# First expert's weights: cast and subtraction moved from the stretch behind attention into the last attention chunk, the subtraction onto GpSimd

## The chip, the cores and the metric

One Trainium2 chip, one core. The metric is the device time of one execution in microseconds; the median of the runs counts. The profiler records one execution.

## What is computed

A layer-norm and cross attention (2 batches of 1024 tokens, width 256, 16 heads, a context of 154 rows with a mask, a softmax with one added zero logit), then a layer-norm and a mixture of 8 experts, of which each token uses one. Cut to what matters here:

```python
x = x + attention(layernorm(x), ctx, mask)        # Wq, Wkv, Wproj, bproj
logits = layernorm(x) @ router_w.T                # chosen expert and its probability
buf[e, pos] = tokens of expert e, at most C = 384
h  = gelu(einsum('ecd,edf->ecf', buf, w1) + b1)   # d = 256, f = 1024
eo = einsum('ecf,efd->ecd', h, w2) + b2
y  = eo[chosen_e, pos] * (chosen_p * kept)
```

## The kernel before

Attention goes in four chunks of 512 tokens, `mix_steps(c)` for c = 0 to 3. Each has 20 steps: a step makes one block of scores on TensorE (`scores`, lines 848 to 855) into one of two PSUM banks, and ScalarE takes its exponential (`exponentials`, line 1134) into one of ten slots. `values` (lines 874, 879) sums slots against the values in three batches for each half of the chunk; in the last chunk they stand at steps 4, 8, 10, 16, 19 and 19. VectorE divides (`divide`, lines 1360, 1362). The rest of the chunk before is woven in by step: `fold` (projection, line 903 on TensorE, 1369 to 1373 on VectorE), `std` (GpSimd, 663 and 665), `xn2` (VectorE, 1381), `nT` (TensorE's turn of xn2, 886), `logits`, `pick`, and the routing: `place` (a prefix count on TensorE at 959, and a chain of small VectorE operations, 1459 to 1482) and `slot` (973).

Every engine runs the same list of steps in its own order and skips those that are not its own, so an engine's queue holds what the list says, one thing behind another, with semaphores between the engines. In the last chunk (c = 3) folds of chunk 2 stand at steps 1, 3, 4 and 5, std behind the last fold, xn2 from step 9 on, each turn one step later and ahead of the values batch of its step, the places of chunks 0, 1 and 2 at steps 3, 6 and 18.

After chunk 3 comes the stage "split" and then the "tail": folds and routing of chunk 3, `fill` (the token lists, line 1489 on), and the expert loop. GpSimd gathers each expert's rows by three indirect DMAs (line 705), and VectorE normalises them (1543 for expert 0, 1551 for the others).

Float32 matmuls of the experts are done as three products of parts: every weight and every activation is split into a high part (a cast to fp32r on ScalarE, `high1`, `high2`) and a low part (the original less the high part, `low1`, `low2`). w1 of an expert is [128, 2, 1024], w2 is [128, 8, 256]: 2048 columns each. In the loop ScalarE makes both high parts of the next expert, VectorE w1's low part in four quarters (1506) between its own steps, GpSimd w2's low part in one piece (698). For expert 0 it is done ahead of the loop: ScalarE casts both in the stage "split" (1196, 1197), VectorE makes w1's low quarters right behind `fill`, and w2's low part (1510) behind the first expert's turned rows. SP loads the third expert's w1 and w2 (497, 501) once w1's quarters and w2's low part of expert 0 are there; b2's load stands ahead of them and waits for the first expert's gathers.

The split weights share SBUF with tiles of attention (the scope `attention` is closed before they are allocated), so they may be written only when the tiles below are done with. Before, the four parts of expert 0 lie on `qs0` and `qs1`, of which `qs1` is read until the last scores of chunk 3.

Of the kernel before, what the change touches and what calls it, by code (L numbers as in the profile page):

```python
# [5 lines left out]
F32 = mybir.dt.float32  # L6
F32R = mybir.dt.float32r
# [3 lines left out]
ALU = mybir.AluOpType  # L11
# [42 lines left out]
MAX_AT = 17  # L54
TURN_AT = 18
PLACE_AT, SLOT_AT = (3, 6, 18), (6, 11, 19)


def mix_steps(c):


    steps = []
    last = c == 3
    for i in range(2 * UN + 1):
        if i < 2 * UN:
            steps.append(("scores", c, i))
        if not last:
            steps += [("scan", c + 1, n) for n in range(TT * AU) if SCANS_AT[c > 0][n] == i]
        if c:
            steps += [("divide", c - 1, (1, t)) for t in range(0 if last else sum(EARLY_DIVIDES), TT) if LAST_DIVIDE_AT[last][t] == i]  # L70
            steps += [("fold", c - 1, t) for t in range(TT) if FOLD_AT[last][t] == i]
            if FOLD_AT[last][-1] == i:
                steps.append(("std", c - 1, None))
            steps += route_steps(c - 1, i - ROUTE_AT[last])
        steps += [("values", c, divmod(n, 3)) for n in range(6) if VALUES_AT[last][n] == i]
        steps += [("divide", c, (0, t)) for t in range(TT) if DIVIDE_AT[last][t] == i]
        if last:
            steps += [("place", k, 0) for k in range(3) if PLACE_AT[k] == i]
            steps += [("slot", k, 0) for k in range(3) if SLOT_AT[k] == i]
        if c == 0 and i == KEYS_AT:  # L80
            steps.append(("keys", 1, 0))
        if c == 0 and i == 2 * UN:
            steps.append(("spread", 1, 0))
        if c < 2 and i == 2 * UN:
            steps += [("divide", c, (1, t)) for t in range(EARLY_DIVIDES[0])]
        if c < 2 and i == STATS_AT[c]:
            steps.append(("stats", c + 2, 0))
        if c < 2 and i == NORM_AT[c]:
            steps.append(("norm", c + 2, 0))
        if not last and i == MAX_AT:  # L90
            steps.append(("max", c + 1, 0))
        if c < 2 and i == TURN_AT:
            steps.append(("turn", c + 2, 0))
        if c < 2 and i == PROJ_AT:
            steps.append(("proj", c + 2, 0))
        if c < 2 and i == MASK_AT:
            steps.append(("mask", c + 2, 0))
    if c < 2:
        steps += [("divide", c, (1, t)) for t in range(EARLY_DIVIDES[0], sum(EARLY_DIVIDES))]
    return steps  # L100
# [109 lines left out]
def build(nc, x, ctx, mask, wq, wkv, wproj, bproj, router, w1, b1, w2, b2, out):  # L210
# [41 lines left out]
    with ExitStack() as stack:  # L252
# [28 lines left out]

        attention = ExitStack()
        sa = make(attention)
        qs = [sa(f"qs{i}", [P, G, CH], F32R) for i in range(2)]
        ks_main = [sa(f"ks_main{b}", [P, G, 2, P], F32R) for b in range(B)]
        ks_rest = [sa(f"ks_rest{b}", [P, G, P], F32R) for b in range(B)]
        kd_hi = sa("kd_hi", [P, KC, HH, MP], F32R)
        pt = sa("pt", [P, UN, CH])
        identb = sa("identb", [P, P], BF16)
        onesb = sa("onesb", [P, P], BF16)  # L290
# [264 lines left out]
        def _(pool):  # L555
# [102 lines left out]
            def std_x1(c, t):  # L658
# [5 lines left out]
                steps.settle()  # L664
                p.tensor_tensor(xr[:, sl, D + 1], var2[:, first_:last_], neghalf[:, first_:last_], ALU.pow).then_inc(rstd_made, last_ - first_)

            def run(list_):
                for step, c, i in list_:
                    if step == "stats":
                        stats_(c)  # L670
                    if step == "norm":
                        norm(c)
                    if step == "std":
                        std_x1(c, i)

            make_consts()
            zero_keys(0)
# [390 lines left out]
        def _(act):  # L1068
# [53 lines left out]
            def maxima(c):  # L1122
                ps = full(("max", c))
                if c:
                    act.wait_ge(l_max[(c - 1) % 2], 32 * ((c - 1) // 2 + 1))
                a.activation(nmT[:, :], ps[0:H, :], ACT.Copy, scale=-1.0).then_inc(small_act, 1)

            def exponentials(c, i):
                n = 2 * UN * c + i
                hf, u = divmod(n, UN)  # L1130
                act.wait_ge(st_full, n + 1)
                if hf:
                    act.wait_ge(pv_done, 3 * (hf - 1) + pv_batch_of(u) + 1)
                a.activation(pt[:, n % UN, :], st_bank[n % 2][:, :], ACT.Exp, scale=SCALE).then_inc(exp_done, 1)  # L1134
# [11 lines left out]
            def run(steps):  # L1146
                for step, c, i in steps:
# [18 lines left out]
                        likely(c)  # L1166
                    if step == "max":
                        maxima(c)

            def zero_maxima(i):  # L1170

# [4 lines left out]
            for stage, c in STAGES:  # L1176
                if stage == "turn":
                    turned_x(c)
                if stage == "proj":
                    proj(c)  # L1180
                    if c == 0:
                        zero_maxima(1)
                if stage == "keys":
                    keys(c)
                if stage == "mask":
                    turn_mask(c)
                if stage == "scan":
                    run(scan_steps())
                if stage == "mix":
                    run(mix_steps(c))  # L1190
                if stage == "split":
                    act.wait_ge(l_w1[0], 16)
                    act.wait_ge(l_w2[0], 16)
                    act.wait_ge(st_full, 2 * UN * NCH)
                    act.wait_ge(pv_done, 3 * 2 * NCH)
                    a.activation(w1_hi[0][:, :, :], w1_sb[0][:, :, :], ACT.Copy).then_inc(w1hi_made, 1)
                    a.activation(w2_hi[0][:, :, :], w2_sb[0][:, :, :], ACT.Copy).then_inc(w2hi_made, 1)
                if stage == "tail":
                    run(tail_steps(c))
                    a.activation(warm[:, :], neghalf[:, 0:1], ACT.Gelu)  # L1200
# [25 lines left out]
            def gelus(e, width):  # L1226
                for f in range(FC):
# [3 lines left out]
                    b_ = b1T[:, bass.ds(e * FC + f, 1)] if not isinstance(e, int) else b1T[:, e * FC + f:e * FC + f + 1]  # L1231
                    a.activation(h32[:, f % 2, 0:width], h_bank[f % 4][:, 0:width], ACT.Gelu, bias=b_)  # L1232
                    a.activation(h_hi[:, f, 0:width], h_bank[f % 4][:, 0:width], ACT.Gelu, bias=b_).then_inc(h_made, 1)  # L1233

            def high1(s):
                a.activation(w1_hi[s][:, :, :], w1_sb[s][:, :, :], ACT.Copy).then_inc(w1hi_made, 1)

            def high2(s):
                a.activation(w2_hi[s][:, :, :], w2_sb[s][:, :, :], ACT.Copy).then_inc(w2hi_made, 1)  # L1239

            act.sem_inc(h_made, 4)
            act.wait_ge(tok_made, 1)
# [13 lines left out]
        def _(dve):  # L1256
# [248 lines left out]
                fs = slice(quarter * (F // 4), (quarter + 1) * (F // 4))  # L1505
                v.tensor_tensor(w1_lo[s][:, :, fs], w1_sb[s][:, :, fs], w1_hi[s][:, :, fs].bitcast(F32), ALU.subtract).then_inc(w1lo_made, 1)

            def low2(s, n):
                dve.wait_ge(w2hi_made, n)
                v.tensor_tensor(w2_lo[s][:, :, :], w2_sb[s][:, :, :], w2_hi[s][:, :, :].bitcast(F32), ALU.subtract).then_inc(w2lo_made, 1)  # L1510

            for t in v_main + v_rest:
                ins = v.memset(t[:], 0.0)
            ins.then_inc(values_zeroed, 1)
            for stage, c in STAGES:
# [14 lines left out]
                    run(tail_steps(c))  # L1530
                if stage == "tail":
                    fill()
                    for quarter in range(4):
                        low1(0, 1, quarter)

            def at(t, e, j):

# [57 lines left out]
            dve.wait_ge(tok_made, 1)  # L1595
            normalise_first()
            turned(0, 0)
            low2(0, 1)
            dve.wait_ge(l_b2, 16)
            with dve.Fori(0, E // 2 - 1) as it:  # L1600
                expert(it, 0, 2)
# [29 lines left out]
```

## Time and profile before

| | |
|---|---|
| median of 3 runs | 375.47 us (375.43 to 378.79) |
| span of the profiled execution | 376.1 us |
| TensorE matmul busy | 309.0 us (82%) |
| TensorE weight load busy | 208.8 us (56%) |
| VectorE busy | 276.1 us (73%) |
| ScalarE busy | 174.0 us (46%) |
| GpSimd busy | 139.2 us (37%) |
| moved by DMA | 43.75 MB |

Names in the profile: PE is TensorE's matmuls, PEld its weight loads, DVE VectorE, ACT ScalarE, POOL GpSimd, SP the engine that issues the loads; a q behind a name is that engine's sequencer. L1360 is a line of the kernel. A row of the timeline gives start, duration, engine, line, operation, output and inputs, how many were merged (x4), and in brackets the idle time of the engine before it and what ended it. Chunk 3 runs from about 169 to 199 us, the tail from 199 to 220, the expert loop from 232 on.

### The profile page before, as it was taken

How to read it: one execution, taken by the hardware profiler on the slowest of the kernel's cores; microseconds unless marked ns; L12 is line 12 of the kernel's file. 1: busy time of each engine (PE TensorE's matmuls, PEld its weight loads, DVE VectorE, ACT ScalarE, POOL GpSimd, SP SyncE). 2: the span in 40 equal slices, each digit the busy share in tenths (PEclk: the TensorE clock that was granted, in tenths of full speed). 3: DMA queues.
4: the chain of work that ended last, by engine and by line, in shares of the span. 5: the costliest groups of instructions: out<-in, count | busy, mean ns of one | idle time of the engine just before them, and what ended most of it. 6: DMA issues, size and time to landing. Idle time of an engine off the chain costs nothing.

```text
span 376.1 us, 6200 instructions
## 1 busy us (share of the span) xinstructions
PE 309.0 (82%) x1947; PEld 208.8 (56%) x1947; DVE 276.1 (73%) x622; ACT 174.0 (46%) x309; POOL 139.2 (37%) x160
## 2 busy tenths in 40 slices
PE   3898799999999999989996704787889879999760
PEld 2454234346355453625442604686879878998750
DVE  5879485778895596949778564578787887879961
ACT  5363233434255323523554221574666758685640
POOL 7899016000230010000101148047656583848343
PEclk9999899999999999999999555999999999999996
DMA  8738691024702280030036037735443745431000
GB/s 220 235 87 219 201 272 63 1 64 142 166 3 95 88 201 14 1 119 0 2 112 224 2 127 186 266 113 162 140 157 124 223 154 149 157 102 35 2 16 11
DMA packets 33069, 43.75 MB, mean 116 GB/s; under 512 B 6267, under 2 KB 24183, under 8 KB 32913
## 3 DMA queue, kind: packets, MB, share of 16 engines
q1 hardware_dynamic: 30737, 38.26, 34.2%
q0 software_dynamic: 2304, 5.14, 5.2%
q8 instruction: 15, 0.25, 0.3%
q14 instruction: 13, 0.11, 0.1%
HBM read 32.24 MB, written 12.22 MB: 118 GB/s over the span
## 4 chain that ended last, share of the span: by engine, by line
PE 43%; DVE 16%; issue 16%; DMA 8%; ACT 6%; SPq 3%; POOL 2%; PEld 2%; PEldq 1%; DVEq 1%; ACTq 1%; POOLq 0%
PE bank L874 7%; PE bank L1024 4%; PE bank L848 4%; PE bank L879 4%; DVE rz L1360 4%; PE bank L903 3%; ACT h_hi L1233 3%; PE bank L851 3%; PE bank L811 3%; PE bank L812 3%; DMA qs<-q_dram 2%; ACT h L1232 2%; DMA xg<-rows,tok_load 2%; PE bank L1012 2%; PE bank L855 2%
## 5 line engine op out<-in xcount | busy, mean ns | idle before, releaser
L1134 ACT ACTIVATE pt<-bank 128x512 f32<-128x512 f32 x80 | 47.0, 598 | 70.3 <-PE bank L851 56.8
L1338 DVE TENSOR_REDUCE mx<-bank 128x4 f32<-128x512 f32 x64 | 42.1, 683 | 14.1 <-PE bank L812 12.9
L1232 ACT ACTIVATE h<-bank,b1T 128x256 f32<-128x256 f32 (+1 forms) x64 | 33.4, 521 | 36.6 <-PE bank L1012 22.2
L663 POOL TENSOR_SCALAR var<-xr 128x1 f32<-128x1 f32 (+1 forms) x7 | 1.8, 261 | 130.3 <-DVE xr L1373 130.3
L698 POOL TENSOR_TENSOR w_lo<-w_sb,w_hi 128x2048 fp32r<-128x2048 f32 x7 | 32.2, 4593 | 44.8 <-ACT w_hi L1239 44.8
L1012 PE MATMUL bank<-gT_hi,w_hi 128*128 128x256 f32 (+1 forms) x128 | 30.6, 322 | 19.0 <-ACT h_hi L1233 11.5
L1360 DVE RECIPROCAL rz<-bank 128x128 f32<-128x128 f32 x32 | 30.4, 949 | 18.2 <-PE bank L879 18.1
L1024 PE MATMUL bank<-w_hi,h_hi 128*128 128x256 f32 x136 | 40.1, 295 | 0.9 <-DVE h_lo L1584 0.5
L1577 DVE SCALAR_TENSOR_TENSOR xg<-y,xg 128x256 f32 (+1 forms) x24 | 37.1, 1546 | 3.2 <-DVE y L1573 2.1
L1024 PE MATMUL bank<-w_lo,h_hi 128*128 128x256 f32 x136 | 38.4, 282 | 0.0
L1024 PE MATMUL bank<-w_hi,h_lo 128*128 128x256 f32 x136 | 38.4, 282 | 0.0
L851 PE MATMUL bank<-qs,ks_main 128*128 128x512 f32 x64 | 37.1, 589 | 0.0
L1584 DVE TENSOR_TENSOR h_lo<-h,h_hi 128x256 fp32r<-128x256 f32 (+1 forms) x64 | 29.6, 473 | 9.6 <-ACT h_hi L1233 8.4
L812 PE MATMUL bank<-kd_hi,q_hi 128*128 128x512 f32 x64 | 36.3, 600 | 0.0
L705 POOL DMA_INDIRECT xg<-rows,tok_load x24 | 30.2, 1256 | 16.5 <-DVE tok_load L1489 9.5
L848 PE MATMUL bank<-maskT,identb 128*128 128x512 bf16 x80 | 31.1, 389 | 4.3 <-DMA qs<-q_dram 2.6
L1012 PEld LDWEIGHTS bank<-gT_hi,w_hi 128*128 128x128 f32 x128 | 21.5, 196 | 21.9 <-ACT h_hi L1233 13.1
L1233 ACT ACTIVATE h_hi<-bank,b1T 128x256 fp32r<-128x256 f32 (+1 forms) x64 | 33.3, 521 | 0.0
L718 POOL DMA_INDIRECT out_dram<-xg,tok_store x24 | 25.4, 1060 | 10.4 <-DVE xg L1577 6.5
L1012 PE MATMUL bank<-gT_hi,w_lo 128*128 128x256 f32 (+1 forms) x128 | 29.0, 308 | 0.0
L1012 PE MATMUL bank<-gT_lo,w_hi 128*128 128x256 f32 (+1 forms) x128 | 28.9, 308 | 0.0
L1024 PEld LDWEIGHTS bank<-w_hi,h_hi 128*128 128x128 f32 x136 | 25.6, 189 | 2.9 <-DVE h_lo L1584 2.7
(177 smaller groups left out, 686.9 us busy)
## 6 DMA issues: line engine op xcount, KB each, us to landing
w_sb<-in_L_ffn_w_dram SPq DMA_DIRECT2D x16, 1024.0 KB, 5.6
qs<-q_dram SPq DMA_DIRECT2D x12, 512.0 KB, 7.0
rows<-xr SPq DMA_DIRECT2D x4, 520.0 KB, 3.2
xr<-in_x_dram SPq DMA_DIRECT2D x4, 512.0 KB, 6.1
q_dram<-q_hi SPq DMA_DIRECT2D x4, 512.0 KB, 2.9
q_dram<-q_lo SPq DMA_DIRECT2D x4, 512.0 KB, 3.6
out_dram<-xr SPq DMA_DIRECT2D x4, 512.0 KB, 4.3
b_sb<-in_L_ffn_b_dram SPq DMA_DIRECT2D x1, 1024.0 KB, 6.8
```

Source lines behind the costliest of these rows:

```text
L698: p.tensor_tensor(w2_lo[e % 2][:, :, :], w2_sb[e % 2][:, :, :], w2_hi[e % 2][:, :, :].bitcast(F32), ALU.subtract).then_inc(w2lo_made, 1)
L812: ins = mm(ps[:, :], q_hi[c % 2][:, half, tok_], kd_hi[:, half, 4 * h4:4 * h4 + 4, 0:P], start=False, stop=True)
L848: mm(ps[:, :], identb[:, :], maskT[c % 2][:, 0 if a is not None else 1, :], start=True, stop=False)
L851: ins = mm(ps[:, :], ks_main[b][:, g, a, :], qs[c % 2][:, g, :], start=False, stop=True)
L1012: ins = mm(ps[:, 0:width], w_[s][:, k, chunk], g_[:, s, k, 0:width], start=(n == 0), stop=(n == 3 * KC - 1))
L1024: ins = mm(ps[:, 0:D], h_[:, f, tile_], w_[s][:, f, :], start=(n == 0), stop=(n == 3 * FC - 1))
L1134: a.activation(pt[:, n % UN, :], st_bank[n % 2][:, :], ACT.Exp, scale=SCALE).then_inc(exp_done, 1)
L1232: a.activation(h32[:, f % 2, 0:width], h_bank[f % 4][:, 0:width], ACT.Gelu, bias=b_)
L1233: a.activation(h_hi[:, f, 0:width], h_bank[f % 4][:, 0:width], ACT.Gelu, bias=b_).then_inc(h_made, 1)
L1338: v.tensor_reduce(mx[:, t, 4 * u:4 * u + 4], scan_bank(c, n)[:, :].rearrange("p (h m) -> p h m", h=4), AX_X, ALU.max).then_inc(scan_read, 1)
L1360: steps.up(v.reciprocal(rz[:, toks], z_bank[:, toks]))
L1577: v.scalar_tensor_tensor(out=r[:, 0, 0:D], in0=y1[:, j, :], scalar=r[:, 0, D + 2:D + 3], in1=r[:, 0, 0:D], op0=ALU.mult, op1=ALU.add).then ...
```

## The change

The casts move into chunk 3: `high1` behind step 2's exponential, `high2` behind step 5's. The low parts, eight pieces of 128 x 512, go to GpSimd, one in each of the steps 3 to 10. VectorE's quarters behind `fill` and its w2 low part ahead of the loop are gone. The attention tiles are allocated in another order, so that the first expert's parts lie on `qs0` (w1's), `ks_main0` (w2's high part) and `kd_hi` (w2's low part), which are free in chunk 3: the first cast waits for the scores of chunk 2, the first w2 low piece for the last scan.

```diff
+HIGH_AT = (2, 5)
+LOW_AT = (3, 4, 5, 6, 7, 8, 9, 10)
...
         if last:
...
+            steps += [("high", c, k) for k in range(2) if HIGH_AT[k] == i]
+            steps += [("low", c, n) for n in range(8) if LOW_AT[n] == i]
...
-        qs = [sa(f"qs{i}", [P, G, CH], F32R) for i in range(2)]
-        ks_main = [sa(f"ks_main{b}", [P, G, 2, P], F32R) for b in range(B)]
-        ks_rest = [sa(f"ks_rest{b}", [P, G, P], F32R) for b in range(B)]
-        kd_hi = sa("kd_hi", [P, KC, HH, MP], F32R)
+        qs, ks_main, ks_rest = [], [], []
+        for b in range(B):
+            qs.append(sa(f"qs{b}", [P, G, CH], F32R))
+            ks_main.append(sa(f"ks_main{b}", [P, G, 2, P], F32R))
+            if b == 0:
+                kd_hi = sa("kd_hi", [P, KC, HH, MP], F32R)
+            ks_rest.append(sa(f"ks_rest{b}", [P, G, P], F32R))
...
+            def low(n):
+
+                if n == 0:
+                    pool.wait_ge(w1hi_made, 1)
+                if n == 4:
+                    pool.wait_ge(w2hi_made, 1)
+                    pool.wait_ge(scan_full, TT * AU * NCH)
+                fs, ds = slice(n * (F // 4), (n + 1) * (F // 4)), slice((n - 4) * (FC // 4), (n - 3) * (FC // 4))
+                if n < 4:
+                    p.tensor_tensor(w1_lo[0][:, :, fs], w1_sb[0][:, :, fs], w1_hi[0][:, :, fs].bitcast(F32),
+                                    ALU.subtract).then_inc(w1lo_made, 1)
+                else:
+                    ins = p.tensor_tensor(w2_lo[0][:, ds, :], w2_sb[0][:, ds, :], w2_hi[0][:, ds, :].bitcast(F32), ALU.subtract)
+                if n == 7:
+                    ins.then_inc(w2lo_made, 1)
...
+                    if step == "high" and i == 0:
+                        act.wait_ge(l_w1[0], 16)
+                        act.wait_ge(st_full, 2 * UN * c)
+                        high1(0)
+                    if step == "high" and i == 1:
+                        act.wait_ge(l_w2[0], 16)
+                        high2(0)
...
-                if stage == "split":
-                    act.wait_ge(l_w1[0], 16)
-                    act.wait_ge(l_w2[0], 16)
-                    act.wait_ge(st_full, 2 * UN * NCH)
-                    act.wait_ge(pv_done, 3 * 2 * NCH)
-                    a.activation(w1_hi[0][:, :, :], w1_sb[0][:, :, :], ACT.Copy).then_inc(w1hi_made, 1)
-                    a.activation(w2_hi[0][:, :, :], w2_sb[0][:, :, :], ACT.Copy).then_inc(w2hi_made, 1)
...
                     fill()
-                    for quarter in range(4):
-                        low1(0, 1, quarter)
...
             turned(0, 0)
-            low2(0, 1)
             dve.wait_ge(l_b2, 16)
```

## Rows read from the trace of the kernel before

**Rows 1.** The page: TensorE's granted clock in 40 slices, and the chain's shares.
```profile
PEclk9999899999999999999999555999999999999996
...
PE 43%; DVE 16%; issue 16%; DMA 8%; ACT 6%; SPq 3%; POOL 2%; PEld 2%; PEldq 1%; DVEq 1%; ACTq 1%; POOLq 0%
```

**Rows 2.** Timeline of ScalarE behind chunk 3 (columns: section on the profile).
```profile
199.15 1.91 ACT L1196 ACTIVATE w_hi<-w_sb 128x2048 fp32r<-128x2048 f32 x1 [3.08 <-PE bank L879]
...
205.76 0.38 ACT L1140 ACTIVATE xn2T<-bank 128x256 f32<-128x256 f32 x1 [2.90 <-PE bank L886]
```

**Rows 3.** Timeline of GpSimd at the first gathers.
```profile
220.60 3.46 POOL L705 DMA_INDIRECT xg<-rows,tok_load  x1 [9.48 <-DVE tok_load L1489]
224.37 1.00 POOL L705 DMA_INDIRECT xg<-rows,tok_load  x1 [0.30 <-issue]
...
232.26 2.21 POOL L705 DMA_INDIRECT xg<-rows,tok_load  x1 [0.30 <-issue]
```

**Rows 4.** Timeline of VectorE over the same stretch.
```profile
220.41 2.48 DVE L1506 TENSOR_TENSOR w_lo<-w_sb,w_hi 128x512 fp32r<-128x512 f32 x4
...
231.32 2.28 DVE L1510 TENSOR_TENSOR w_lo<-w_sb,w_hi 128x2048 fp32r<-128x2048 f32 x1
238.07 1.06 DVE L1551 TENSOR_SCALAR gn<-xg 128x256 f32 x3 [4.47 <-DMA xg<-rows,tok_load]
```

**Rows 5.** Waits of SP's queue: who for whom, total us, times, longest.
```profile
SPq L501 <- DVE w_lo L1510: 3.0, 1, 3.0
```

**Rows 6.** Timeline of ScalarE in chunk 3.
```profile
171.43 1.08 ACT L1134 ACTIVATE pt<-bank 128x512 f32<-128x512 f32 x2 [0.69 <-PE bank L851]
...
177.41 0.60 ACT L1134 ACTIVATE pt<-bank 128x512 f32<-128x512 f32 x1 [3.19 <-PE bank L851]
```

**Rows 7.** Timeline of TensorE in chunk 3.
```profile
174.90 1.06 PE L874 MATMUL bank<-pt,v_main 128*32 128x512 f32 x8
...
178.53 0.19 PE L959 MATMUL bank<-onehot,trib 128*128 128x32 bf16 x1
...
179.37 0.39 PE L848 MATMUL bank<-maskT,identb 128*128 128x512 bf16 x1
...
183.25 0.44 PE L886 MATMUL bank<-ident,xn 128*128 128x128 f32 x2
183.62 1.06 PE L879 MATMUL bank<-pt,v_rest 128*32 128x512 f32 x8
```

**Rows 8.** Groups of GpSimd by line and form: busy us, mean ns, idle before.
```profile
L698 POOL TENSOR_TENSOR w_lo<-w_sb,w_hi 128x2048 fp32r<-128x2048 f32 x7 | 32.2, 4593 | 44.8 <-ACT w_hi L1239 44.8
...
L653 POOL TENSOR_TENSOR xr<-xr,bp_sb 128x256 f32<-128x256 f32 x16 | 11.3, 738 | 4.9 <-DVE xn L1282 4.9
```

**Rows 9.** Timelines of GpSimd and of VectorE in the expert loop.
```profile
249.69 4.57 POOL L698 TENSOR_TENSOR w_lo<-w_sb,w_hi 128x2048 fp32r<-128x2048 f32 x1 [13.91 <-ACT w_hi L1239]
...
250.60 3.94 DVE L1577 SCALAR_TENSOR_TENSOR xg<-y,xg 128x256 f32 x1 [0.19 <-DVE y L1573]
```

**Rows 10.** Line 1577 alone: shortest, median and longest ns, first and last start.
```profile
L1577 DVE SCALAR_TENSOR_TENSOR xg<-y,xg x24: 484/486/4748, 247.2 to 367.4; 128x256 f32 x18, 128x256 f32<-128x256 f32 x6
```

**Rows 11.** Timeline of VectorE in chunk 3.
```profile
174.40 0.18 DVE L1461 TENSOR_TENSOR ebs<-ebase,onehot 128x32 f32<-128x32 f32 x1
...
177.51 0.42 DVE L1369 TENSOR_TENSOR xr<-bank,xr 128x256 f32<-128x256 f32 x1
...
181.36 0.69 DVE L1476 TENSOR_TENSOR negm<-lane,pos 128x512 bf16<-128x512 f32 x1
...
182.79 0.74 DVE L1381 TENSOR_SCALAR xn<-xr 128x256 f32<-128x256 f32 x2
185.61 0.96 DVE L1360 RECIPROCAL rz<-bank 128x128 f32<-128x128 f32 x1 [2.09 <-PE bank L879]
```

**Rows 12.** Timeline of GpSimd in chunk 3.
```profile
180.06 1.03 POOL L665 TENSOR_TENSOR xr<-var,neghalf 128x4 f32<-128x4 f32 x1
```

**Rows 13.** Busy us of each engine from 232 to 236, then the granted clock.
```profile
232.00:236.00 4.00, 3.75 (x17) 3.75 (x18) 1.60 (x1) 1.54 (x4) 3.21 (x2) 0.50 0.96 302
```

More of the change, by code:

```diff
@@ L674, in run @@
                         std_x1(c, i)
+                    if step == "low":
+                        low(i)
             make_consts()
@@ L1126, in maxima, with high1, high2 @@
                 a.activation(nmT[:, :], ps[0:H, :], ACT.Copy, scale=-1.0).then_inc(small_act, 1)
+            def high1(s):
+                a.activation(w1_hi[s][:, :, :], w1_sb[s][:, :, :], ACT.Copy).then_inc(w1hi_made, 1)
+            def high2(s):
+                a.activation(w2_hi[s][:, :, :], w2_sb[s][:, :, :], ACT.Copy).then_inc(w2hi_made, 1)
             def exponentials(c, i):
@@ L1233, in gelus @@
                     a.activation(h_hi[:, f, 0:width], h_bank[f % 4][:, 0:width], ACT.Gelu, bias=b_).then_inc(h_made, 1)
[L1235 to L1239, printed above, removed]
             act.sem_inc(h_made, 4)
@@ L1506, in low1 @@
                 v.tensor_tensor(w1_lo[s][:, :, fs], w1_sb[s][:, :, fs], w1_hi[s][:, :, fs].bitcast(F32), ALU.subtract).then_inc(w1lo_made, 1)
-            def low2(s, n):
-                dve.wait_ge(w2hi_made, n)
-                v.tensor_tensor(w2_lo[s][:, :, :], w2_sb[s][:, :, :], w2_hi[s][:, :, :].bitcast(F32), ALU.subtract).then_inc(w2lo_made, 1)
             for t in v_main + v_rest:
```

## The prediction

> **What bounds the kernel now.** I read the page first. TensorE makes up 43% of the chain that ended last, VectorE 16%, and TensorE's clock is at half speed (1.2 instead of 2.4 GHz) in slices 23 to 25, 207 to 235 us [rows 1]; so the kernel is an attention part ahead of that gap, a serial stretch (last folds, routing, first gather), and the expert loop behind it. The change touches the last attention chunk (steps 0 to 19 of chunk 3, 169 to 199 us) and the serial stretch. The chain of waits, read over these two places, says what sets the end: in chunk 3 TensorE's matmuls with VectorE pieces between them, and in the serial stretch VectorE, then GpSimd issuing the gather of the first expert's rows, then the gather's landing. Then I read the timelines of each engine over those two places.
>
> In the serial stretch ScalarE's two casts of the first expert's weights (lines 1196, 1197) run from 199.15 and its next work, at 205.76, waits for TensorE [rows 2]: hidden. VectorE's four w1_lo quarters run 220.41 to 222.89, and its next job is the first landed tile, which can't come before the gather's issue ends at 224.06 [rows 3]; its w2_lo runs 231.32 to 233.60, and VectorE then idles 4.47 us until the second expert's rows have landed [rows 4]. So by VectorE's own queue all of the removed work is off the path. But the gather issues on GpSimd tell more: one issue takes about 1.00 us, the first took 3.46, and it began inside the four quarters and ended 1.17 us behind their end; the eighth took 2.21, began under w2_lo (231.32 to 233.60) and ended 0.87 behind it. GpSimd seems to be held off while VectorE does these subtractions. The first issue is on the path: all later gathers, the turn, the first expert's matmuls follow it.
>
> **What is removed.** Without the quarters the first issue should take its 1.00 us: up to 3.46 - 1.00 = 2.46 us earlier; of the 1.17 behind VectorE's end, some 0.2 us more than the 0.87 of the other case may be its own cost as the first. I take 2.3; the lower end is 0, if all of the length is the first call's own. Everything behind (the third landing, the load of b2 that waits for it, the second expert's gathers, which follow each other at 1.3 us) moves with it. The removed w2_lo (2.28 us) has the wait of 4.47 us as cover: 0. One thing is lost there: SP's load of the third expert's w2 waited 3.0 us for w2_lo [rows 5] and now goes out at once behind its w1, so that three megabytes rather than two are queued while the second expert's last gather is on the wires; that landing is what VectorE waits for at 238.07. The queue was already full with b2 and w1 until then, so I take 0; if w2 takes a third of the traffic for those 3.0 us it is some 0.9 us late.
>
> **What ScalarE gets.** high1 (1.91 us, [rows 2]) comes behind exponential 2, so exponential 3 starts about 173.9 and not 171.9 (the row of two at 171.43, [rows 6]) and ends at 174.5. The first that needs it is the values batch of step 4 at 174.90 [rows 7]: hidden with 0.4 us to spare. high2 comes behind exponential 5 (177.41 to 178.0) and ends at 179.9; exponential 6 starts only there and ends at 180.5. The scores of step 8 need it, and stood at 179.37: 1.1 us late, on a TensorE without idle time there. The cover of this is only whatever makes TensorE late anyway, below.
>
> **What GpSimd gets.** Eight subtractions of 128x512. A 128x2048 one takes 4.593 us and a 128x256 addition 0.738 [rows 8]: 2.15 ns a column, so 0.738 + 256 x 2.15 ns = 1.29 us each, 10.3 in all. GpSimd itself has the room (it is idle for most of chunk 3). The question is VectorE. While GpSimd made a w2_lo (249.69 to 254.26), VectorE's 128x256 operation with two SBUF inputs, began at 250.60 and took 3.94: it ended only 0.28 us after GpSimd [rows 9]. Over the 24 of its kind the median is 0.486 and the longest 4.748 [rows 10], and the long ones lie beside a GpSimd subtraction, expert after expert. So I take it that a GpSimd subtraction of weights holds off every VectorE operation that has two SBUF inputs (and, with less evidence, tensor_scalar out of SBUF), and the other way about.
>
> In chunk 3 VectorE has exactly such work: place(k) is a chain of them, and xn2 (line 1381) another, and VectorE is busy without a break up to 183.5 [rows 11]. Step by step:
> - low 0 starts when high1 is done, about 173.95, and ends 175.25. VectorE comes to ebs (two SBUF inputs) at 174.40: 0.85 late. low 1 follows in the gap between two dependent operations and holds the next one for some 1.15 more. From there VectorE is 2.0 us late. Its fold at 177.51 frees the bank that TensorE's place at 178.53 wants [rows 7, 11], 0.6 us of slack: TensorE 1.4 late. The 1.1 of high2 falls inside this.
> - The std step of chunk 2 stands ahead of low 2 in GpSimd's queue, so low 2 starts when the power at 180.06 (1.03 us, [rows 12]) is done, about 2.0 later than before: 183.1. VectorE is then in the second place, before its psel (181.36 before, 183.4 now). I expect one GpSimd piece to slip in at each gap between dependent operations, three in all: ahead of psel, ahead of the products of line 1481, and ahead of xn2. Each holds VectorE for about 1.29 - 0.1 = 1.2 us, so 3.5.
> - So xn2 of the first tile is 2.0 + 3.5 = 5.5 us late. TensorE's turn of it (183.25, right behind its making) stands in order ahead of the last values batch of the half (183.62) [rows 7], and everything of the chunk queues behind: 5.5 on the path. TensorE had no idle time to speak of from there to 199, so nothing is won back. The last three pieces fall mostly into VectorE's wait for that batch (2.09 us long before 185.61, [rows 11]); I add 0.3 for one that catches the third xn2.
>
> Bounds of this step: 0, if VectorE were never held (then 1.1 from ScalarE remains); 3.2, if small operations of four elements pass, as they did beside the power at 180.06, and only psel and the wider ones are held; 6.7 with a fourth piece ahead of the last jslot; 10.3 less the first free parts, about 9, if GpSimd's pieces leave no gap for VectorE.
>
> A rule of the Trainium skill bears on both halves. SBUF — State Buffer, Who interferes with whom, has VectorE and GpSimd share one read and write port pair, locked for a whole instruction, and says that a VectorE instruction with two SBUF inputs contends with a GpSimd one that reads SBUF. The 3.94 us of [rows 9] agrees. The same section adds, as an inference, that tensor_tensor does not stall the writing of DMA descriptors, since it takes only the read side; by that rule the first issue's 3.46 us is its own, the tail wins 0, and the sum would be 2.3 us worse. The eighth issue's 2.21 us under w2_lo [rows 3] speaks against it.
>
> **Sum.** Against the profiled span of 376.1: + 5.5 + 0.3 (chunk 3 later) - 2.3 (first gather) + 0 (third w2) = + 3.5, 379.6 us. The median of the runs is 375.47, 0.6 below that span, so 379.0. A measurement here can tell about 1% (3.75 us) from no change.
>
> **Rivals.**
> - Not held, faster. VectorE slips through between GpSimd's pieces or its late work has cover: what remains is ScalarE's 1.1 and the gather's - 2.3, so - 1.2, 374.3. For it: the small products beside the power at 180.06 were not held. Against it: every two-input operation under a weight subtraction was held. It decides from a chunk delay below 2.3 us. Chance 0.14.
> - Partly held: the 3.2 of the lower bound, less 2.3: + 0.9, 376.4 (range 375.5 to 377.5). Chance 0.17.
> - Forecast, 5.5 to 6.7 in the chunk: 378 to 380.5. Chance 0.41.
> - GpSimd's pieces run on without a gap (as VectorE's four quarters did, which let no gather issue in): 9 - 2.3 = + 6.7, 382.2. A TensorE idle for over 4 us might also lose its clock, as in the serial stretch [rows 1]; it came back only after some 4 us of matmuls at half speed in the expert stage [rows 13]: 2 us more, 384. Chance 0.15.
> - The first issue is long of itself: chunk 5.8, tail 0: + 5.8, 381.3. Chance 0.13.
>
> **How the numbers follow.** The likeliest is the forecast, 379.0. Leaving out the best half of the first rival and the worst of the fourth gives 374.4 to 383.5. Faster than 371.7 would need more than the whole gain of the gather: 0.03. Above 379.2 lie nearly half of the forecast and the last two rivals: 0.44. The rest is within 1%: 0.53.
>
> **What would show it.** In the profile after: GpSimd subtractions of 128x512 near 1.29 us, two at 174 and six from 183; VectorE operations in place and xn2 stretched to over 1 us; TensorE idle ahead of the turn of line 886, released by xn; the chunk's end at 205 rather than 199; the first gather issue at about 1.0 to 1.2 us; the second expert's landing no later than 8 us from its issue. The prediction is wrong if VectorE's operations in chunk 3 keep their lengths, if TensorE's idle time there stays below 2 us, or if the first gather issue stays at 3.4.

## The result, and the profile after it

The changed kernel took 383.67 us (median of 4 runs, 382.75 to 385.50), the kernel before, timed beside it, 375.45 (4 runs, 374.17 to 378.79): ratio 1.0203, 95% interval 1.0162 to 1.0245. The changed kernel was timed twice more in the experiments, 380.96 and 381.39, with ratios 1.0115 (1.0058 to 1.0172) and 1.0166 (1.0128 to 1.0204). It is slower by one to two per cent. (The medians are of all executions; the ratios leave out those more than 1.5% above the fastest of their kernel.) I had said 379.0, between 374.4 and 383.5, with "within 1%" a little likelier than "slower".

The profiled execution has a span of 381.8 us and was timed at 383.65. Before the profiled span was 376.1, and the same 1.85 us outside the span make that an execution of some 378, 2.5 above the median. Its surplus is in one place: from 40 to 45 us its TensorE clock was 0.71 of full speed, in the one after 1.00. So I compare stretches with each other, never times since the span's start. The anchor is the start of the third fold of chunk 3, a matmul group ahead of every wait that the change adds to TensorE: it starts 7.42 us behind the last values batch of chunk 2 both before and after. It began at 173.86 before and 171.88 after. The end of the chunk is its last slot matmul. First before, on TensorE:

```profile
173.86 1.10 PE L903 MATMUL bank<-wp_sb,att 128*128 128x256 f32 x4 [0.28 <-DVE xr L1369]
...
186.52 0.35 PE L973 MATMUL bank<-negm 128*128 128x24 bf16 x8
...
198.93 0.36 PE L973 MATMUL bank<-negm 128*128 128x24 bf16 x8
```

And after (timeline of TensorE; lines are 25 higher), answering to [rows 7]:

```profile
171.88 1.10 PE L928 MATMUL bank<-wp_sb,att 128*128 128x256 f32 x4 [0.28 <-DVE xr L1394]
...
177.31 0.18 PE L984 MATMUL bank<-onehot,trib 128*128 128x32 bf16 x1 [0.62 <-DVE xr L1394]
...
187.25 0.69 PE L911 MATMUL bank<-ident,xn 128*128 128x128 f32 x2 [4.92 <-DVE xn L1406]
187.86 1.94 PE L904 MATMUL bank<-pt,v_rest 128*32 128x512 f32 x8
...
193.04 0.35 PE L998 MATMUL bank<-negm 128*128 128x24 bf16 x8
...
205.02 0.36 PE L998 MATMUL bank<-negm 128*128 128x24 bf16 x8
```

From anchor to last slot it was 25.07 us before (198.93 - 173.86) and is 33.14 now (205.02 - 171.88): + 8.07. The turn of xn2 (line 911) came 9.39 behind the anchor and now 15.37: + 5.98, with two new waits for VectorE, 0.62 ahead of the place and 4.92 ahead of the turn. From the turn to the second slot it was 3.27 (186.52 - 183.25) and is now 5.79: + 2.52. The values batch in it takes 1.94 where it took 1.06. The granted clock says why (windows: stretch, its length, busy us and instructions of each engine, then TensorE's granted clock, DMA share, GB/s):

```profile
180.00:186.00 6.00, 2.33 (x16) 0.73 (x9) 5.78 (x9) 1.08 (x2) 6.00 (x6) 0.98 0.00 0
186.00:192.00 6.00, 4.75 (x20) 1.36 (x21) 2.85 (x3) 0.38 (x1) 2.31 (x2) 0.50 0.00 0
```

TensorE did 2.33 us of work in the six before 186 and got half its clock (1.2 GHz) for the six behind. The rest of the chunk won 0.43 back. What made the turn late is on GpSimd and VectorE, answering to [rows 11]. GpSimd:

```profile
171.87 2.51 POOL L683 TENSOR_TENSOR w_lo<-w_sb,w_hi 128x512 fp32r<-128x512 f32 x2 [32.67 <-ACT w_hi L1154]
...
180.30 2.51 POOL L683 TENSOR_TENSOR w_lo<-w_sb,w_hi 128x512 fp32r<-128x512 f32 x2
182.77 5.54 POOL L686 TENSOR_TENSOR w_lo<-w_sb,w_hi 128x512 fp32r<-128x512 f32 x4
```

VectorE in the same stretches:

```profile
172.23 0.18 DVE L1398 BATCH_NORM_AGGREGATE xr<-stats 128x2 f32<-128x6 f32 x1
...
172.42 0.77 DVE L1486 TENSOR_TENSOR ebs<-ebase,onehot 128x32 f32<-128x32 f32 x1
...
173.60 0.94 DVE L1494 TENSOR_SCALAR over<-pos 128x4 f32<-128x4 f32 x3
...
178.83 0.18 DVE L1486 TENSOR_TENSOR ebs<-ebase,onehot 128x32 f32<-128x32 f32 x1
...
179.43 0.31 DVE L1494 TENSOR_SCALAR over<-pos 128x4 f32<-128x4 f32 x3
...
180.31 1.28 DVE L1497 TENSOR_TENSOR jslot<-jslot,over 128x4 f32<-128x4 f32 x1
181.51 0.15 DVE L1498 SCALAR_TENSOR_TENSOR pos<-over,pos 128x4 f32<-128x4 f32 x1
181.70 1.66 DVE L1501 TENSOR_TENSOR negm<-lane,pos 128x512 bf16<-128x512 f32 x1
183.28 1.31 DVE L1503 TENSOR_TENSOR negm<-lane,jslot 128x96 bf16<-128x96 f32 x1
184.63 1.13 DVE L1506 TENSOR_SCALAR negm<-negm,part 128x96 bf16<-128x96 bf16 x1
185.68 0.25 DVE L1507 TENSOR_TENSOR negm<-negm,tilefirst 128x96 bf16<-128x96 bf16 x1
186.04 2.43 DVE L1406 TENSOR_SCALAR xn<-xr 128x256 f32<-128x256 f32 x2
```

A piece takes 1.25 us (2.51 / 2). In the second place nearly every VectorE operation beside the pieces is held for about the length of one: a four-element one (line 1497) takes 1.28 instead of 0.16, psel (line 1501) 1.66 instead of 0.69. Two slip through between pieces, at 181.51 and 185.68. ebs (line 1486) and the three tensor_scalar of the first place, at 172.42 and 173.60, were held too; in the second place, beside no piece, they take 0.18 and 0.31. The batch-norm aggregation at 172.23 starts inside the first piece and takes 0.18 us, as beside no piece, although it reads SBUF.

Behind the chunk, the first and the eighth gather issue on GpSimd, answering to [rows 3]:

```profile
226.58 1.31 POOL L730 DMA_INDIRECT xg<-rows,tok_load  x1 [9.51 <-DVE tok_load L1514]
...
237.35 1.00 POOL L730 DMA_INDIRECT xg<-rows,tok_load  x1 [0.30 <-issue]
```

and their landings on VectorE, answering to [rows 4]:

```profile
233.16 0.41 DVE L1562 TENSOR_SCALAR gn<-xg 128x256 f32<-128x256 f32 x1 [1.26 <-DMA xg<-rows,tok_load]
...
241.62 1.06 DVE L1570 TENSOR_SCALAR gn<-xg 128x256 f32 x3 [6.43 <-DMA xg<-rows,tok_load]
```

The first issue fell from 3.46 to 1.31 us. From its start to the third landed tile it is 6.58 us (233.16 - 226.58) against 8.77 (229.37 - 220.60): - 2.19. The eighth issue, at 237.35, fell too, from 2.21 to 1.00 us, since w2's low part no longer lies beside it. From the third tile to the second expert's tiles it is 8.46 (8.70 before). In the profiles of the experiments without w2's low part on VectorE the same stretch is 8.27 once and 7.33 to 7.75 otherwise, so this part of the gather gains as well, and the third w2, which now goes out early, shows no net cost.

| stretch | before | after | difference |
|---|---|---|---|
| start to anchor (untouched) | 173.86 | 171.88 | - 1.98 |
| anchor to last slot of the chunk | 25.07 | 33.14 | + 8.07 |
| last slot to first gather issue | 21.67 | 21.56 | - 0.11 |
| issue to third landing | 8.77 | 6.58 | - 2.19 |
| to the second expert's landing | 8.70 | 8.46 | - 0.24 |
| from there to the end | 138.03 | 140.18 | + 2.15 |
| span | 376.1 | 381.8 | + 5.7 |

The last + 2.15 belongs to this execution rather than to the change. Its clock fell in two stretches of the loop:

```profile
250.00:268.00 18.00, 14.42 (x97) 14.01 (x95) 13.51 (x23) 10.73 (x20) 11.02 (x7) 0.81 0.53 151
358.00:364.00 6.00, 4.47 (x25) 4.48 (x26) 5.93 (x6) 3.59 (x6) 4.00 (x1) 0.72 0.01 3
```

Both were at 1.00 before, and in the two later profiles of the changed kernel this last stretch is 137.95 and 137.93.

### The profile page after: what moved, and what is told of

The parts are those of the page before. It is cut to its first block, busy times and chain, and to the rows that moved or that the text cites. A ratio compares the mean times of both kernels' runs of the same rounds, so it can differ in the third digit from the quotient of the medians.

```text
span 381.8 us, 6188 instructions
## 1 busy us (share of the span) xinstructions
PE 313.8 (82%) x1932; PEld 212.8 (56%) x1947; DVE 278.5 (73%) x617; ACT 173.7 (45%) x309; POOL 145.8 (38%) x168
## 4 chain that ended last, share of the span: by engine, by line
PE 40%; DVE 20%; issue 16%; DMA 7%; ACT 5%; PEld 3%; SPq 2%; POOL 2%; PEldq 1%; DVEq 1%; ACTq 0%; POOLq 0%
PE bank L899 6%; PE bank L1049 4%; PE bank L904 4%; DVE rz L1385 4%; PE bank L876 3%; PE bank L873 3%; PE bank L928 3%; ACT h_hi L1264 3%; PE bank L836 2%; PE bank L837 2%; PEld bank L1049 2%; DMA qs<-q_dram 2%; PE bank L1037 2%; DMA xg<-rows,tok_load 2%; ACT h L1263 2%
## 5 line engine op out<-in xcount | busy, mean ns | idle before, releaser
L1037 PE MATMUL bank<-gT_hi,w_hi 128*128 128x256 f32 (+1 forms) x128 | 31.6, 330 | 17.2 <-ACT h_hi L1264 9.6
L837 PE MATMUL bank<-kd_hi,q_hi 128*128 128x512 f32 x64 | 35.2, 583 | 0.0
L1037 PEld LDWEIGHTS bank<-gT_hi,w_hi 128*128 128x128 f32 x128 | 22.6, 207 | 20.1 <-ACT h_hi L1264 11.3
L730 POOL DMA_INDIRECT xg<-rows,tok_load x24 | 25.8, 1074 | 16.5 <-DVE tok_load L1514 9.5
L1037 PE MATMUL bank<-gT_hi,w_lo 128*128 128x256 f32 (+1 forms) x128 | 30.2, 320 | 0.0
L1037 PE MATMUL bank<-gT_lo,w_hi 128*128 128x256 f32 (+1 forms) x128 | 30.1, 319 | 0.0
L1049 PEld LDWEIGHTS bank<-w_hi,h_hi 128*128 128x128 f32 x136 | 26.4, 194 | 2.6 <-DVE h_lo L1603 2.4
L873 PE MATMUL bank<-maskT,identb 128*128 128x512 bf16 x65 | 25.2, 388 | 1.7 <-issue 1.5
```

The costliest lines, as they stand in the source:

```text
L837: ins = mm(ps[:, :], q_hi[c % 2][:, half, tok_], kd_hi[:, half, 4 * h4:4 * h4 + 4, 0:P], start=False, stop=True)
L873: mm(ps[:, :], identb[:, :], maskT[c % 2][:, 0 if a is not None else 1, :], start=True, stop=False)
L1037: ins = mm(ps[:, 0:width], w_[s][:, k, chunk], g_[:, s, k, 0:width], start=(n == 0), stop=(n == 3 * KC - 1))
L1049: ins = mm(ps[:, 0:D], h_[:, f, tile_], w_[s][:, f, :], start=(n == 0), stop=(n == 3 * FC - 1))
```

## The experiments

The first four ran beside one series of the kernel before (median 376.50), the next four beside a second (376.06), the last two beside a third (375.15). "Tail" is anchor to last slot, 25.07 us before. The anchor starts 7.42 or 7.43 us behind the last values batch of chunk 2 in all of them.

**The low parts wait until the chunk's xn2 rows are made.** This takes GpSimd's pieces away from place and xn2 and leaves the rest.

```diff
-LOW_AT = (3, 4, 5, 6, 7, 8, 9, 10)
+LOW_AT = (12,) * 8
...
                 if n == 0:
                     pool.wait_ge(w1hi_made, 1)
+                    pool.wait_ge(xn2_made, 3 * TT)
```

> The changed kernel, but GpSimd's eight subtractions wait until VectorE has made the fourth xn2 of chunk 2; everything else as changed. Theory (the two engines hold each other off, and that is what made chunk 3 longer): TensorE's idle time ahead of the turn of xn (4.92 us in the changed kernel) is gone, its clock stays at full speed through chunk 3, chunk 3 (first fold to last slot) takes 29 to 30.5 us rather than 37.1, and the first gather issue stays near 1.3 us, so 373 to 375 us in all. Rival (ScalarE's casts in chunk 3, or the other order of the tiles, cost the time): 380 us or more, as chunk 3 keeps its 37 us.

Measured 377.48, ratio 1.0027 (0.9990 to 1.0065): not the 373 to 375 that I expected, since the new place of the pieces isn't free. The tail is 28.35: 4.8 us of the 8.07 went with the place of the pieces alone, and what remains is the casts and the routing work on which the pieces now lie. GpSimd, then VectorE, in this kernel:

```profile
190.12 4.98 POOL L684 TENSOR_TENSOR w_lo<-w_sb,w_hi 128x512 fp32r<-128x512 f32 x4 [8.76 <-DVE xn L1407]
```

```profile
191.16 0.95 DVE L1386 RECIPROCAL rz<-bank 128x128 f32<-128x128 f32 x1
192.14 0.29 DVE L1388 TENSOR_TENSOR att<-bank,rz 128x128 f32<-128x128 f32 x1
...
192.83 1.09 DVE L1424 TENSOR_TENSOR below<-lg,lmax 128x32 f32<-128x32 f32 x1
193.95 1.20 DVE L1431 SCALAR_TENSOR_TENSOR rank<-below,first 128x32 f32<-128x32 f32 x1
195.19 0.19 DVE L1434 TENSOR_REDUCE best<-rank 128x4 f32<-128x32 f32 x1
```

This sorts the operations. Beside the pieces a reciprocal out of a PSUM bank (0.95), a product with one operand in a bank (0.29) and a reduction (0.19) keep their lengths. The two with both inputs in SBUF (lines 1424 and 1431) go from 0.19 to over 1 us.

**The casts alone.** High parts in chunk 3, low parts on VectorE in their old places.

```diff
-LOW_AT = (3, 4, 5, 6, 7, 8, 9, 10)
+LOW_AT = (99,) * 8
...
+                    for quarter in range(4):
+                        low1(0, 1, quarter)
...
+            low2(0, 1)
```

> ScalarE's casts in chunk 3 and the tiles in the new order as changed, but the low parts made by VectorE in the old places (quarters behind the token lists, w2's ahead of the loop). Theory: only the 1.1 us of the second cast's delay can show: 375.5 to 376.6 us, first gather issue again 3.4 us. Rival (ScalarE is the cost): 380 us or more.

Measured 376.78, ratio 1.0000 (0.9964 to 1.0035). The tail is 25.98, so the casts cost 0.9 us. They do it where I had put it, at the scores that wait for exponential 6:

```profile
178.16 0.39 PE L873 MATMUL bank<-maskT,identb 128*128 128x512 bf16 x1 [0.88 <-ACT pt L1165]
```

The first gather issue is back at 3.44. So the gain there belongs to the low parts' leaving VectorE and not to the casts.

**Late low parts, and casts in wider gaps.** As the first, with the casts in steps 4 and 8.

```diff
-HIGH_AT = (2, 5)
+HIGH_AT = (4, 8)
```

> As e1_late, with ScalarE's casts behind the exponentials of steps 4 and 8, where it idled 3.2 and 2.05 us before, rather than 2 and 5. Theory: no exponential is late, so this is the same as e1_late or up to 1 us less: 373 to 374 us. Rival (casts are hidden in either place): no difference from e1_late.

Measured 377.10, ratio 1.0031 (0.9986 to 1.0075), where I expected 373 to 374. The tail is 27.44 against 28.35: 0.9 less, the casts' price a second time; the medians (377.10 and 377.48) can't tell the two apart. The other 2.37 are the held routing operations of the first experiment.

**Four subtractions put back on VectorE at the gather.** The changed kernel, with four of the same form where the quarters stood, into a buffer that is filled later anyway.

```diff
+                    for quarter in range(4):
+                        fs = slice(quarter * (F // 4), (quarter + 1) * (F // 4))
+                        hi = w1_hi[0][:, :, fs].bitcast(F32)
+                        v.tensor_tensor(w1_lo[1][:, :, fs], hi, hi, ALU.subtract)
```

> The changed kernel with four VectorE subtractions of 128x512 with two SBUF inputs put back behind the token lists (their result is thrown away). Theory (VectorE's subtractions hold the gather's issue off): the first issue goes from 1.31 back to about 3.4 us and the whole is 2.2 us longer than the changed kernel, 385.9 us. Rival (the descriptors are not stalled by such an operation, the first issue was long for another reason): issue stays at 1.3 us, 383.7 us.

Measured 384.59, ratio 1.0215 (1.0155 to 1.0276). The first issue, on GpSimd:

```profile
228.07 3.44 POOL L730 DMA_INDIRECT xg<-rows,tok_load  x1 [9.51 <-DVE tok_load L1514]
```

From issue to third landing it is 9.06 again (6.58 without). Their results go nowhere that matters, so it is their presence on VectorE that costs: the first issue isn't long of itself. The eighth issue, with nothing of w2 beside it, keeps 1.00 us here, and in the casts-alone kernel, where w2's low part is on VectorE, it takes 2.21: each subtraction holds the issue that it lies beside and no other. The changed kernel wasn't timed in this series; against its medians elsewhere (380.96 to 383.67) this one is 0.9 to 3.6 slower, so the price of 2.2 us is read from the stretches alone.

**Both casts and all pieces earlier, under waits of VectorE.** high2 and the w2 pieces go ahead of the maxima of chunk 2, high1 and the w1 pieces ahead of chunk 3's first step.

```diff
+    if last:
+        steps.append(("high", c, 0))
+        steps += [("low", c, n) for n in range(4)]
...
+        if c == 2 and i == MAX_AT:
+            steps.append(("high", c, 1))
+            steps += [("low", c, n) for n in range(4, 8)]
...
-            steps += [("high", c, k) for k in range(2) if HIGH_AT[k] == i]
-            steps += [("low", c, n) for n in range(8) if LOW_AT[n] == i]
```

> The changed kernel with its steps put where nobody wants the engines: ScalarE's cast of w2 in step 17 of chunk 2 ahead of the maxima (it idled 2.2 us there before), GpSimd's four w2 pieces right behind it, the cast of w1 ahead of chunk 3's first exponential (5.1 us idle before) and the four w1 pieces behind that; so the eight pieces run from about 162 to 172 us, where VectorE waits or divides out of PSUM. Theory (only VectorE operations with two SBUF inputs or out of SBUF are held, and only while a piece runs): chunk 3 from the third fold to the last slot takes 25.1 us as before the change (33.1 changed), the gather's 2.2 us stay won, 374.3 us on a chip where the kernel before takes 376.5. Rival (GpSimd's subtractions cost whatever they lie beside, or the tiles' order costs): 1 to 6 us over that.

Measured 373.56 (12 runs), ratio 0.9914 (0.9883 to 0.9945): faster than both kernels. GpSimd and VectorE:

```profile
160.32 5.01 POOL L690 TENSOR_TENSOR w_lo<-w_sb,w_hi 128x512 fp32r<-128x512 f32 x4 [21.06 <-ACT w_hi L1161]
165.30 4.95 POOL L687 TENSOR_TENSOR w_lo<-w_sb,w_hi 128x512 fp32r<-128x512 f32 x4
...
218.72 1.31 POOL L734 DMA_INDIRECT xg<-rows,tok_load  x1 [9.49 <-DVE tok_load L1518]
```

```profile
165.66 0.96 DVE L1389 RECIPROCAL rz<-bank 128x128 f32<-128x128 f32 x1 [5.37 <-PE bank L908]
```

The first four pieces lie in a wait of VectorE of 5.37 us, the next four mostly beside reciprocals and products out of banks, which aren't held. The tail is 25.07, to the hundredth that of before, and the issue is 1.31. Ahead of the anchor the pieces cost nothing either: from the fourth fold of chunk 2 to the anchor it is 37.65 us (37.62 before). What is left is the gather's gain: from first issue to the second expert's tiles this profile takes 14.54 us where the one before took 17.47, 2.9 less, and the medians differ by 2.5.

**Only the four w2 pieces late.** The w1 pieces stay where the change put them.

```diff
                 if n == 4:
                     pool.wait_ge(w2hi_made, 1)
+                    pool.wait_ge(xn2_made, 3 * TT)
```

> The changed kernel, but the four w2 pieces wait for the fourth xn2 of chunk 2, so only two of the six pieces that followed std stay in the second place. Theory: each piece in the way costs VectorE its own length, so four fewer take TensorE's wait ahead of the turn of xn from 4.92 us to about 1.0 (4 x 1.2 less, but w2's pieces now hold pick for up to 0.7), and TensorE's clock doesn't fall there; third fold to last slot 27 to 29 us, so 378 us in all. Rival (the first pieces already cost the whole, or the clock falls at any wait): 381 us or more, turn at half speed.

Measured 377.61, ratio 1.0045 (1.0013 to 1.0077). The tail is 28.40. TensorE at the turn:

```profile
184.71 0.44 PE L912 MATMUL bank<-ident,xn 128*128 128x128 f32 x2 [2.26 <-DVE xn L1407]
185.07 1.06 PE L905 MATMUL bank<-pt,v_rest 128*32 128x512 f32 x8
```

The wait is 2.26 instead of 4.92, and behind it the values batch takes 1.06: the clock held. So the four w2 pieces cost 2.66 us of wait, less than the 3.9 that I expected, and with it the clock.

**Two instructions instead of eight.** Each low part whole, 128x2048.

```diff
-                    p.tensor_tensor(w1_lo[0][:, :, fs], w1_sb[0][:, :, fs], w1_hi[0][:, :, fs].bitcast(F32),
-                                    ALU.subtract).then_inc(w1lo_made, 1)
+                    p.tensor_tensor(w1_lo[0][:, :, :], w1_sb[0][:, :, :], w1_hi[0][:, :, :].bitcast(F32),
+                                    ALU.subtract).then_inc(w1lo_made, 4)
...
```

> The changed kernel with the eight pieces made two GpSimd instructions of 128x2048, at the places of the first w1 and the first w2 piece. Theory (a GpSimd subtraction holds VectorE to its end, once for each): w1's holds the place of chunk 0 for some 4 us and w2's the place of chunk 1 or the xn for 4.5: two VectorE operations of 4 to 4.5 us instead of eight of 1 to 1.7, third fold to last slot 33 us or up to 2 more, 382 to 385 us. Rival (cutting into pieces lets VectorE through): clearly more, 387 us.

Measured 382.04, ratio 1.0121 (1.0051 to 1.0190). The tail is 34.77. GpSimd at the first of them, and VectorE at both:

```profile
173.50 4.55 POOL L683 TENSOR_TENSOR w_lo<-w_sb,w_hi 128x2048 fp32r<-128x2048 f32 x1 [32.70 <-ACT w_hi L1153]
```

```profile
174.05 4.05 DVE L1485 TENSOR_TENSOR ebs<-ebase,onehot 128x32 f32<-128x32 f32 x1
...
184.60 4.54 DVE L1496 TENSOR_TENSOR jslot<-jslot,over 128x4 f32<-128x4 f32 x1
```

One small operation is held until a 4.5 us instruction ends, and behind it the others run free until the next: the hold is per instruction and lasts until its end. Eight pieces against two make no difference that the times tell (1.0115 and 1.0121, beside the same series, four executions each), although the tail in this profile is 1.6 to 2.4 us longer than in those of the changed kernel (33.14 and 32.33).

**The changed kernel again**, beside the last three.

> The changed kernel as it is, on the same chip as the others. Theory (chunk 3 longer by 8.1 us, first gather shorter by 2.2, the rest the same but for the clock): 5.6 to 6 us over the kernel before. Rival (the expert loop, 2.2 us longer in the first trace, is longer in every run): 8 us over it, and the loop again over 140 us.

Measured 380.96, ratio 1.0115 (1.0058 to 1.0172): 4.9 us over the kernel before. From the second expert's landing to the end it is 137.95, so the rival (a longer loop in every run) falls. The tail is 32.33, the wait at the turn 4.65 and the batch behind it 1.94; the clock came back within the batch's second half (1.52 against 1.93), so turn to slot takes 4.81.

**The wait at the turn filled with matmuls.** The changed kernel, where TensorE does 18 matmuls that nobody reads ahead of its wait for xn2. It was made to settle whether the clock is what stretched the work behind the wait.

```diff
             def turn_row(c, t):
+                if c == NCH - 2 and t == 0:
+                    for n in range(18):
+                        mm(a_bank[1][:, :], identb[:, :], maskT[1][:, 0, :], start=(n == 0), stop=(n == 17))
                 pe.wait_ge(xn2_made, c * TT + t + 1)
```

> The changed kernel with 18 idle matmuls of 128x512 in bfloat16 (identb by the mask, into the spare bank a_bank[1], which nobody reads before it is started afresh) put on TensorE ahead of its wait for xn2 of the first tile in chunk 3. They take about 3.9 us at 0.22 each and lie inside the 4.7 to 4.9 us in which TensorE waited there; the output is unchanged. Theory A (some 1.5 to 2.5 us of the chunk's delay come from TensorE's clock, which fell to half after that wait): the values batch behind the turn takes about 1.0 instead of 1.94, from the turn to slot 2 it is 3.3 us instead of 4.8 to 5.8, and the chunk's tail (third fold to last slot) falls from 32.3 to 33.1 to about 30.6; the time some 2 us below the changed kernel's. Theory B (the stretch behind the turn is long for what VectorE and ScalarE still owe, not for the clock): the tail stays at 32 to 33. Theory C (the filler costs of itself): the turn comes later than 15.4 us behind the third fold, and the tail grows.

**The changed kernel beside it.**

> The changed kernel itself, beside the one with the filled wait on the same chip. By theory A it loses the clock again in the turn's wait, its values batch takes 1.9 us, the tail is 32 to 33 us, and it is some 2 us slower than the filled one; by theory B and C it is level with it or faster.

Measured 378.98 filled (ratio 1.0088, 1.0059 to 1.0118) and 381.39 unfilled (1.0166, 1.0128 to 1.0204): 2.4 us less, intervals apart. TensorE, filled (lines 3 higher):

```profile
172.26 1.10 PE L931 MATMUL bank<-wp_sb,att 128*128 128x256 f32 x4 [0.29 <-DVE xr L1397]
...
187.70 0.44 PE L914 MATMUL bank<-ident,xn 128*128 128x128 f32 x2 [1.09 <-DVE xn L1409]
188.07 1.06 PE L904 MATMUL bank<-pt,v_rest 128*32 128x512 f32 x8
...
190.96 0.35 PE L1001 MATMUL bank<-negm 128*128 128x24 bf16 x8
...
203.38 0.36 PE L1001 MATMUL bank<-negm 128*128 128x24 bf16 x8
```

and unfilled, on the same chip:

```profile
171.49 1.10 PE L928 MATMUL bank<-wp_sb,att 128*128 128x256 f32 x4 [0.28 <-DVE xr L1394]
...
186.86 0.69 PE L911 MATMUL bank<-ident,xn 128*128 128x128 f32 x2 [4.92 <-DVE xn L1406]
187.47 1.94 PE L904 MATMUL bank<-pt,v_rest 128*32 128x512 f32 x8
...
192.18 0.35 PE L998 MATMUL bank<-negm 128*128 128x24 bf16 x8
...
204.49 0.36 PE L998 MATMUL bank<-negm 128*128 128x24 bf16 x8
```

The turn comes 15.44 and 15.37 behind the anchor, so the fill costs nothing and VectorE is as late as ever. But turn to slot is 3.26 against 5.32, and the tail 31.12 against 33.00. In the filled kernel the tail is + 6.05 over before and first issue to second landing - 3.14 (14.33 against 17.47): + 2.9, where the medians say 378.98 - 375.15 = + 3.83. Other stretches differ by about 1 us from profile to profile, so this sum can't be had closer.

## Why the prediction was wrong where it was

The mechanism (the two engines hold each other off) held; the sum did not, and its largest miss is a term that I left out of it.

- **"So xn2 of the first tile is 2.0 + 3.5 = 5.5 us late", and 0.3 for the third xn2.** The turn is 5.98 later, and with the clock kept the whole tail grows by 6.05; 5.8 was said. Inside it two errors offset each other. low 0 and low 1 cost VectorE about 1.2, not 2.0: ebs + 0.59 and the three tensor_scalar + 0.63 over the free lengths. The second group held more than my three: jslot + 1.12 (1.28 - 0.16), psel + 0.97, and the products of lines 1503 and 1506 + 1.06 and + 0.88, 4.0 in all, and some 0.8 at xn2 (half of 2.43 - 0.74). 1.2 + 4.0 + 0.8 = 6.0. I had counted one piece per group of work; it is nearly one per operation out of SBUF.
- **The step that failed: what a late turn costs TensorE.** I wrote "5.5 on the path" and left it there. TensorE then stood idle for 4.92 us, its clock went to half, and the 3.27 us of work behind took 5.79. I had named this loss only as an add-on to the rival where GpSimd's pieces run on without a gap ("might also lose its clock", "2 us more"), although my own sum, with 5.5 us of lateness on a TensorE that had no other work ahead of the turn, made the same idle time. Filling the wait gives 1.9 us of tail and 2.4 us of the median back: shown, not argued. With this term the sum would have been + 5.5 to + 6; the three comparisons of the changed kernel gave + 8.2, + 4.9 and + 6.2.
- **The rest of the first comparison.** Tail + 8.07 and gather - 2.19 make + 5.9, while the medians of that comparison differ by 8.2. The 2.15 us that its profiled execution lost in the expert loop at a lower clock are the like of it. They are absent from the other two profiles of the same kernel. That the other three runs of it lost the same there is not shown. My range ended 0.2 below this median and holds the two later ones.
- **ScalarE, "1.1 us late".** 0.9 with the casts alone, and covered in the change by VectorE's larger lateness, as said.
- **The gather, 2.3.** 2.19 measured to the third landing (1.8 to 2.2 over all profiles without the quarters), issue 1.31 where I had 1.0 to 1.2, and 3.44 as soon as four subtractions stand on VectorE again. This ends the rival that the first issue is long of itself. The rule weighed there, from the Trainium skill's SBUF — State Buffer, Who interferes with whom, has an inferred half: a tensor_tensor leaves descriptor writing alone. For the issue as a whole these runs go the other way, 3.44 to 3.46 us against 1.31. But the issue also reads its row numbers (tok_load) out of SBUF, and no run shows which of the two was held. The rule's main half, an exclusive lock for a whole instruction, agrees with the 4.05 and 4.54 us of the undivided low parts.
- **"The removed w2_lo ... 0".** It had cover on VectorE, but the issue that it held (2.21 us, [rows 3]) is on the way to the second expert's landing, and I gave its removal nothing. Issue 1.00, and 14.3 to 15.0 us from first issue to that landing against 17.47 before and 17.23 with the casts alone: 2.2 to 3.1 us won, not 2.3.
- **"Not held" and "partly held".** Both fell with the jslot row: an operation of four elements was held for 1.28 us. Their evidence was that such operations passed beside GpSimd's power of 1.03 us, and they still do (last section): a power is not a subtraction.
- **Third w2, 0.** No net cost: 8.46 us against 8.70. But the freed eighth issue lies in the same stretch, so a small cost under its gain isn't ruled out. The two other profiles of the changed kernel have 7.74 and 7.72.
- **The chances.** I gave 0.44 to slower by over 1% and 0.53 to no change. With the clock's 2 us in the likeliest case these would have stood the other way about. "The chunk's end at 205" came true as a time (205.02) by chance: the span had started 2 us better, and the stretch was 2.3 longer than I meant.

## What to carry to other kernels

Subtractions moved to GpSimd are free only while VectorE waits or works out of PSUM banks. Count one hold of up to the piece's length for nearly every VectorE operation out of SBUF (reductions and the batch-norm aggregation apart) that falls beside a piece, however small, and put the move under a wait of VectorE, as the version at 0.9914 does. Look for the hold in the other direction too: each indirect-DMA issue of GpSimd beside a VectorE subtraction. Where a sum makes TensorE wait for several microseconds, read what its clock did behind like waits elsewhere in the trace and add that to the likeliest case, not to a rival. Compare stretches between fixed instructions and not times since the start, since single executions of this kernel differ by 2 us for the clock alone.

## What the runs showed of the hardware that I had not expected

- Length doesn't matter to the hold: 128x4 took 1.28 us beside a piece of 1.25, 4.54 beside one of 4.54.
- Single-input operations are not all alike. A tensor_reduce kept its 0.19 us beside the pieces, while tensor_scalar was held (three in 0.94 instead of 0.31, 1.13 instead of 0.25).
- Not every GpSimd instruction holds. Beside its power over 128x4 (1.03 us from 179.29 in the changed kernel) VectorE's small operations with two SBUF inputs took 0.15 to 0.16 us, their free length. What sets the power apart from the subtractions, its kind or its four elements, no run tried.
- Of the waits at the turn, 4.65 and 4.92 us of idle TensorE were followed by half clock and a batch of 1.94 us, 2.26 us by a batch of 1.06. With two undivided low parts 3.42 us were followed by one of 1.71, but there another wait of 3.26 us had come 9.5 us earlier, so what the shorter wait does alone stays open.
- The pieces' own length varies: the four of w2 took 5.54 us in the changed kernel and 4.98 behind the xn2 rows. Operations of VectorE were held in both, so what sets it apart is open; no run tried it.
